# Convolved projections computed channel-major from raw weights, and four output chunks split in two parts, in a decoder layer

**Trace summary.** How to read it: one execution, slowest core, us unless ns; L and a number is a source line. 1 busy time by engine, 2 the same in 40 slices (tenths; PEclk the granted TensorE clock), 3 DMA queues, 4 the chain that set the end, 5 groups by cost and what they waited for, 6 DMA issues and landing times.

```text
span 315.3 us, 4824 instructions; the slowest of 8 cores (295.4 to 315.3 us)
## 1 busy us (share of the span) xinstructions
PE 302.4 (96%) x1742; PEld 212.2 (67%) x1742; DVE 232.1 (74%) x436; ACT 191.8 (61%) x310; POOL 67.3 (21%) x65
## 2 busy tenths in 40 slices
PE   7899997899999999999999999999999999989995
PEld 7445644766586877666768686566866769878874
DVE  4687866875989595968697765859968765588761
ACT  6458679759866654878455566757362765744310
POOL 4801102322070202320232230223225110000001
PEclk9999999888888888888888888889999999999999
DMA  5996998983598684633867475296961549440000
GB/s 121 322 347 189 306 324 303 352 341 135 188 323 286 229 310 162 236 137 131 290 245 266 153 249 185 95 323 243 336 211 51 174 182 305 170 166 2 0 2 33
DMA packets 11743, 66.41 MB, mean 211 GB/s; under 512 B 1928, under 2 KB 2824, under 8 KB 4936
## 3 DMA queue, kind: packets, MB, share of 16 engines
q1 hardware_dynamic: 11432, 66.11, 61.0%
q10 hardware_dynamic: 288, 0.00, 0.0%
HBM read 65.58 MB, written 0.52 MB: 210 GB/s over the span
## 4 chain that ended last, share of the span: by engine, by line
PE 85%; DVE 4%; ACT 3%; DMA 3%; issue 3%; SPq 0%; DVEq 0%; ACTq 0%
PE project L943 31%; PE out_sum L943 20%; PE transposed L916 10%; PE project L949 10%; PE mixed L1020 6%; DMA ring<-w_in_dram 3%; PE decay_logs L1008 2%; PE decay_logs L1149 2%; PE project L1176 1%; ACT high L464 1%; DVE conv L762 1%; DVE low L308 1%; PE out_sum L949 1%; ACT decay L533 1%; ACT conv L507 0%
## 5 line engine op out<-in xcount | busy, mean ns | idle before, releaser
L308 DVE TENSOR_TENSOR low<-ring,high 128x2048 fp32r<-128x2048 f32 (+1 forms) x36 | 76.9, 2155 | 7.0 <-ACT high L464 3.7
L943 PE MATMUL out_sum<-ring,gm 128*128 128x512 f32 x128 | 65.5, 660 | 0.0
L464 ACT ACTIVATE high<-ring 128x2048 fp32r<-128x2048 f32 (+1 forms) x31 | 56.5, 1826 | 2.0 <-DMA ring<-wq_dram 1.2
L943 PE MATMUL project<-high,xh 128*128 128x512 f32 (+1 forms) x128 | 55.0, 430 | 0.7 <-ACT xh L464 0.7
L762 DVE SCALAR_TENSOR_TENSOR conv<-transposed,cw,conv 128x127 f32<-128x127 f32 (+2 forms) x192 | 50.5, 339 | 3.2 <-ACT conv L507 3.2
L943 PE MATMUL project<-low,xh 128*128 128x512 f32 (+1 forms) x128 | 52.5, 410 | 0.0
L431 POOL TENSOR_TENSOR xch<-hsT,dtT 128x512 f32<-128x512 f32 x16 | 19.0, 1188 | 153.0 <-ACT hsT L464 153.0
L943 PEld LDWEIGHTS out_sum<-ring,gm 128*128 128x128 f32 x128 | 26.0, 210 | 27.4 <-issue 26.8
L943 PE MATMUL project<-ring,xT 128*128 128x512 f32 x88 | 42.3, 623 | 1.4 <-DMA ring<-w_in_dram 1.4
L784 DVE TENSOR_TENSOR gm<-transposed,nw 128x512 f32<-128x512 f32 x16 | 11.1, 691 | 38.3 <-PE transposed L916 38.3
L949 PE MATMUL project<-high,xl 128*128 128x512 f32 (+1 forms) x128 | 36.3, 410 | 0.0
(11 more groups left out here) (158 smaller groups left out, 407.9 us busy)
## 6 DMA issues: line engine op xcount, KB each, us to landing
ring<-w_in_dram SPq DMA_DIRECT2D x36, 1024.0 KB, 9.3
ring<-w_out_dram SPq DMA_DIRECT2D x16, 1024.0 KB, 7.0
ring<-wq_dram SPq DMA_DIRECT2D x4, 768.0 KB, 5.6
ring<-wo_dram SPq DMA_DIRECT2D x4, 768.0 KB, 9.4
ring<-w_ffn_dram SPq DMA_DIRECT2D x1, 1024.0 KB, 6.1
ring<-wk_dram SPq DMA_DIRECT2D x1, 768.0 KB, 5.7
ring<-wv_dram SPq DMA_DIRECT2D x1, 768.0 KB, 6.0
ring<-lora_dram SPq DMA_DIRECT2D x1, 512.0 KB, 9.3
```

The lines of the kernel that those rows point to most:

```text
L308: subtract(lo, raw, hi.bitcast(F32), ALU.subtract).then_inc(s_low, 1)
L464: nc.scalar.activation(dst, src, ACT.Copy, **kw).then_inc(done, 1)
L943: ins = mm(dst, x, w, start=start and k == 0, stop=stop and not lows and k == len(terms) - 1)
```

**Timings so far.**

| what | value |
|---|---|
| median of 3 runs | 319.04 us (318.75 to 319.14) |
| the profiled execution's own time | 317.12 us |
| its span, core 0 | 315.3 us |
| spans of cores 0 and 1, mean granted clock | 315.3 and 314.9 us, 0.905 and 0.903 |
| spans of cores 2 to 7, mean granted clock | 295.4 to 299.3 us, 0.993 to 1.000 |
| busy, core 0: PE, DVE, ACT, POOL | 302.4, 232.1, 191.8, 67.3 us |
| TensorE waiting for others, whole span | 12 waits, 9.2 us in all, the longest 1.7 us |
| HBM read | 65.58 MB, 210 GB/s over the span |

**Computes.**

```python
# one core: x is (128, 512); W_in has 8192 gate rows, 8192 hs rows, 1024 B rows, 1024 C rows, 128 dt rows
proj = layernorm(x) @ in_proj_w.T
gate, hBC, dt = proj[:, :8192], proj[:, 8192:8192 + 10240], proj[:, -128:]
hBC = silu(causal_conv_4_taps_along_the_sequence(hBC) + conv_b)     # per channel
hs, B, C = hBC[:, :8192], hBC[:, 8192:9216], hBC[:, 9216:]
dt = clip(softplus(dt + dt_bias), 0, 100)
Y = (C B^T * L(dt)) @ (hs * dt) + hs * D                 # per head, L = lower-triangular decays
g = Y * silu(gate)
out = rmsnorm_by_group(g) * norm_w @ out_proj_w.T        # 8 groups of 1024 channels
x = x + out
# then cross-attention with a context, and a feed-forward layer with adapters, each with a residual
```

**Change tried.** The kinds hs, B and C are no longer split. Each of their 128-column weight pieces becomes the stationary operand against x transposed, so that the product comes out by channel; the copies to `pre` and the transposes of rows go. The hs products from chunk 3 on all go to PJ[0], the gate's to PJ[1]. The out chunks 3, 7, 9 and 11 are split like the gate chunks, and so is their g (`gh`, `gl`). The load order and the order on ScalarE and VectorE are adapted.

```diff
+FINE = [3, 7, 9, 11]
-SPLIT = {"hs": "act", "gate": "act", "B": "act", "C": "act", ...}
-SPLITS = [c for c in CHUNKS if c[0] in SPLIT and c not in START + [("gate", 0), ("hs", 1), ("hs", 2), ("gate", 1)] + [("hs", 3)] + [("hs", t + 3) for t in range(2, NB - 3, BURST)]]
+SPLIT = {"gate": "act", "out": "act", "wk": "act", "wv": "act", "wq": "act", "wo": "vector", "ffn": "vector"}
+SPLITS = [c for c in USES if c[0] == "gate" and c[1] > 1 or c[0] == "out" and c[1] in FINE]
+SPLITS += [c for c in CHUNKS if c[0] in SPLIT and c[0] not in ("gate", "out")]
...
         for t in range(NB):                      # schedule(): order of the loads
             if t + 2 < NB:
                 add("hs", t + 2, True)
-            for kind, i in extra(t):
-                add(kind, i, True)
+            if t - 1 in FINE:
+                chunks.append(("out", t - 1))
             if t >= 1:
                 uses.append(("out", t - 1))
             if t + 1 < NB:
                 add("gate", t + 1, False)
-            if t >= 1:
+            if t >= 1 and t - 1 not in FINE:
                 chunks.append(("out", t - 1))
+            for kind, i in extra(t):
+                add(kind, i, True)
...
             # ScalarE
-            def rows(kind, i):
-                n, u = order(kind, i), unit(kind, i)
-                act.wait_ge(s_used, done(kind, i))
-                if u >= 2:
-                    act.wait_ge(s_preT, u - 1)
-                copy(pre[:, u % 2], PJ[n % 2][:, :], s_pj)
+            def g_high(t):
+                act.wait_ge(s_gm, t + 1)
+                copy(gh[:, :, :], gm[:, :, :], s_gh)
...
             # VectorE
+            def g_low(t):
+                dve.wait_ge(s_gh, FINE.index(t) + 1)
+                tt(gl[:, :, :], gm[:, :, :], gh[:, :, :].bitcast(F32), ALU.subtract).then_inc(s_gl, 1)
...
             # TensorE
-            def project(kind, i, between=None):
-                n = order(kind, i)
-                if n >= 2:
-                    pe.wait_ge(s_pj, n - 1)
-                product(PJ[n % 2][:, :], xT, xh, xl, (kind, i), CH, s_used, between=between)
-
-            def rows_transposed(kind, i):
-                ...
-                transposes(unit_bank(kind, i), pieces(pre[:, u % 2], CPT, 128), s_preT)
+            def gate_product(t, between=None):
+                if t:
+                    pe.wait_ge(s_pj, t)
+                product(PJ[1][:, :], xT, xh, xl, ("gate", t), CH, s_used, between=between)
+
+            def conv_product(kind, i, between=None):
+                ...
+                elif kind == "hs" and i:
+                    pe.wait_ge(s_conv, convolved("hs", i - 1 if i > 3 else 0))
+                w, dst = loaded(kind, i), unit_bank(kind, i)
+                for c in range(CPT):
+                    for k in range(KT):
+                        cols = slice(k * CH + c * 128, k * CH + (c + 1) * 128)
+                        ins = mm(dst[:, c * S:(c + 1) * S], w[:, cols], xT[:, k, :], start=k == 0, stop=k == KT - 1)
+                    if between is not None and c == CPT // 2 - 1:
+                        between()
+                ins.then_inc(s_used, 1)
...
             def g_transposed(t):
                 pe.wait_ge(s_g, t + 1)
-                pe.wait_ge(s_conv, 12 * unit("hs", min(t + 2, NB - 1)) + 12)
-                if t == NB - 1:
+                if t:
                     pe.wait_ge(s_gm, t)
+                else:
+                    pe.wait_ge(s_conv, convolved("hs", 1))
...
             def out_product(t):
-                pe.wait_ge(s_gm, t + 1)
+                if t in FINE:
+                    pe.wait_ge(s_gl, FINE.index(t) + 1)
+                else:
+                    pe.wait_ge(s_gm, t + 1)
                 ...
-                product(OUT[:, :], gm, None, None, ("out", t), D, s_used,
+                product(OUT[:, :], gm, gh, gl, ("out", t), D, s_used,
```

More of the change, by code:

```diff
@@ L49, in schedule @@
 def schedule():
-    project, units, chunks, uses = [], [], [], []
+    units, chunks, uses = [], [], []
     def add(kind, i, unit):
-        project.append((kind, i))
         chunks.append((kind, i))
@@ L77, in schedule @@
     uses += [("out", NB - 1), ("wk", 0)] + wq[:3] + [("wv", 0), wq[3]] + wo + [("lora", 0), ("ffn", 0)]
-    return project, units, chunks, uses
+    return units, chunks, uses
 def extra(t):
@@ L87 @@
 START = [("hs", 0), ("B", 0), ("C", 0)]
-PROJECT, UNITS, CHUNKS, USES = schedule()
-SPLIT = {"hs": "act", "gate": "act", "B": "act", "C": "act", "wk": "act", "wv": "act", "wq": "act", "wo": "vector", "ffn": "vector"}
-SPLITS = [c for c in CHUNKS if c[0] in SPLIT and c not in START + [("gate", 0), ("hs", 1), ("hs", 2), ("gate", 1)] + [("hs", 3)] + [("hs", t + 3) for t in range(2, NB - 3, BURST)]]
+UNITS, CHUNKS, USES = schedule()
+SPLIT = {"gate": "act", "out": "act", "wk": "act", "wv": "act", "wq": "act", "wo": "vector", "ffn": "vector"}
+SPLITS = [c for c in USES if c[0] == "gate" and c[1] > 1 or c[0] == "out" and c[1] in FINE]
+SPLITS += [c for c in CHUNKS if c[0] in SPLIT and c[0] not in ("gate", "out")]
 def high_done(kind, i):
@@ L185, in decoder_layer @@
             decay = sb1("decay", [128, DECAYS, HB, S])
-            pre = sb1("pre", [128, 2, CH])
             conv = sb1("conv", [128, 2, CPT, S])
@@ L196, in decoder_layer @@
             gm = sb1("gm", [128, CPT, S])
+            gh = sb1("gh", [128, CPT, S], F32R)
+            gl = sb1("gl", [128, CPT, S], F32R)
             ss = sb1("ss", [128, NB])
@@ L245, in decoder_layer @@
         s_cum, s_seg = sem("cum_stored"), sem("seg_loaded")
-        s_pj = sem("projection_read")
-        s_preT, s_tap, s_conv, s_silu = sem("rows_transposed"), sem("first_tap"), sem("tap_added"), sem("conv_silu")
+        s_pj = sem("gate_read")
+        s_tap, s_conv, s_silu = sem("first_tap"), sem("tap_added"), sem("conv_silu")
         s_cb, s_cbm = sem("cb_product"), sem("cb_masked")
@@ L251, in decoder_layer @@
         s_y, s_y1, s_g, s_ss = sem("y_product"), sem("y_added"), sem("gated"), sem("squares")
-        s_gT, s_gm = sem("g_transposed"), sem("g_weighted")
+        s_gT, s_gm, s_gh, s_gl = sem("g_transposed"), sem("g_weighted"), sem("g_high"), sem("g_low")
         s_gs, s_gv, s_gr, s_res = sem("group_squares"), sem("group_variance"), sem("group_root"), sem("residual_added")
@@ L264, in unit @@
             return UNITS.index((kind, i))
-        def order(kind, i):
-            return PROJECT.index((kind, i))
         def done(kind, i):
@@ L320, in unit_bank, with convolved @@
         def unit_bank(kind, i):
-            return T0 if kind == "hs" else (Y if kind == "B" else OUT) if i == 0 else T1
+            if kind == "hs":
+                return {1: T0, 2: T1}.get(i, PJ[0])
+            return (Y if kind == "B" else OUT) if i == 0 else T1
         def q_bank(kv):
             return PJ[0 if kv == 1 else 1]
+        def convolved(kind, i):
+            return 12 * unit(kind, i) + 12
         def cb_bank(n):
@@ L489, in _ @@
             nc.scalar.activation(e[:, :], e[:, :], ACT.Exp).then_inc(s_exp0, 1)
-            def rows(kind, i):
-                n, u = order(kind, i), unit(kind, i)
-                act.wait_ge(s_used, done(kind, i))
-                if u >= 2:
-                    act.wait_ge(s_preT, u - 1)
-                copy(pre[:, u % 2], PJ[n % 2][:, :], s_pj)
             def first_tap(kind, i):
                 u, tile = unit(kind, i), unit_tile(kind, i)
-                act.wait_ge(s_preT, u + 1)
+                act.wait_ge(s_used, done(kind, i))
                 if kind == "hs" and i >= 2:
@@ L516, in gate @@
             def gate(t):
-                n = order("gate", t)
                 act.wait_ge(s_used, done("gate", t))
@@ L520, in gate @@
                     act.wait_ge(s_g, t)
-                nc.scalar.activation(sg[:, :], PJ[n % 2][:, :], ACT.Silu).then_inc(s_pj, 1)
+                nc.scalar.activation(sg[:, :], PJ[1][:, :], ACT.Silu).then_inc(s_pj, 1)
             def hs_rows(t):
@@ L544, in kq_ready @@
                 copy(dst, src[0:XD, :].rearrange("p (h s) -> p h s", s=S), s_kqTe)
-            rows("hs", 0)
             act.wait_ge(s_par, 32)
             first_tap("hs", 0)
-            rows("B", 0)
             first_tap("B", 0)
@@ L552, in _ @@
             copy(dtT[:, :].rearrange("p (u k j) -> p k u j", k=4, j=4), T1[:, 0:NH].rearrange("p (k u j) -> p k u j", k=4, j=4), s_dtT)
-            rows("C", 0)
+            first_tap("C", 0)
             silu("hs", 0)
-            first_tap("C", 0)
-            rows("hs", 1)
+            first_tap("hs", 1)
             silu("B", 0)
             hs_rows(0)
-            first_tap("hs", 1)
             silu("C", 0)
@@ L562, in _ @@
             decays(0)
-            rows("hs", 2)
             decays(1)
@@ L576, in _ @@
                         first_tap(kind, i)
[L577 to L582, removed]
+                if t - 1 in FINE:
+                    g_high(t - 1)
                 for b in late[1:2]:
                     decays(b)
```

(62 more changed lines are left out.)

**Effect.** Faster: a run takes 8.4% less time than it did.

The changed kernel took 292.72 us (median of 4, 292.45 to 293.88), the kernel before beside it 319.09 us (median of 4, 318.75 to 321.61): ratio 0.9165, 95% interval 0.9112 to 0.9218. Measured again, it took 292.68 us (median of 7) against 300.72 us (median of 17): ratio 0.973, interval 0.9702 to 0.9758. The two comparisons differ in the kernel before: in its first profiled execution (317.12 us) two cores ran for about half the span at a granted clock of 0.81, and the four executions timed with it took as long as others on record with such cores (318.65 to 321.15 us), while in sixteen of the seventeen later ones no core had such a stretch.

A forecast was written before the change was run, and what follows sets the result against it. TensorE was taken to set the pace, busy all the time between 80 and 200 us. 319.0 us less 2.8 us of its work and 1.2 us of early waiting gave 315.0 us, range 309.5 to 319.3 us.

The forecast's parts named there:

- TensorE's work: Convolution and out chunks on TensorE: eleven unsplit +5.7 us, nine raw -4.3 us, four out -4.2 us; net about -2.8 us.
- the sum's first term: Whole kernel: the time before the change, 319.0 us, from which the forecast savings were subtracted.
- no more than the four wide ones: Raw convolution chunk, weights stationary: sixteen 128-column products take about 4.25 us, against 4.20 us raw, weight loads hidden.
- The waiting: Early, from 38.58 us and in TensorE's small gaps up to 60 us: lighter ScalarE work saves 1.2 us.
- neither is the bound in the middle: Middle of the kernel: ScalarE and VectorE do not bound it, so most of their saved work is worth nothing.
- The rival: Granted clock: more four-pass work stretches the low level by 35 us, adding 6.7 us, to about 321.7 us; slower: 0.15.

**Why the prediction was wrong.**

The prediction was 315.0 us, from 319.0 us less 2.8 us of TensorE's work and 1.2 us of its waiting; 292.7 us was measured, outside its range. The direction was right, the base was not, and the term for the work came out right in part by luck.

**The main cause of the measured -26.4 us is the granted clock of the kernel before, which accounts for about 18.4 us; the change itself is worth 8.0 us.** In the profiled execution of the kernel before (317.12 us) core 0 ran at a granted clock of 0.81 from 55 to 214 us and ended at 315.3 us, while cores 2 to 7, at the whole clock, ended at 295.4 to 299.3 us. The four executions behind its 319.09 us have no clock by core on record, but their times (318.75 to 321.61 us) are those of executions with such a pair of cores. In seventeen later executions of that same kernel, sixteen without such a stretch, the median was 300.72 us; the changed kernel beside it took 292.68 us. In the four executions of the changed kernel in the first comparison no core fell.

The step that failed is thus the sum's first term: "319.0 us" was taken as the base, with the low stretch in it, as if the changed kernel would run through the same stretch, and the clock was considered only as a way to a slower time. The table of spans by core told beforehand what hung on it: six of eight cores ended 16 to 20 us earlier, so the time stood or fell with one pair of cores. Where a pair of cores did fall, a forecast of this kind comes near: the changed kernel with idle copies added on ScalarE, 293.6 us at the whole clock, took 314.0 us in its one execution with a fallen pair, beside 318.65 us and more for the kernel before.

**TensorE's work.** The step said that the eleven chunks that were split cost 0.52 us each without their transposes, that nine raw ones lose their transposes, and that four out chunks save 1.05 us each, net -2.8 us. Measured on the cores at the whole clock, its busy time went from 281.2 to 278.2 us, -3.0 us. That these agree is in part luck, as the terms were those of the low clock and one was missing. At the whole clock a chunk in two parts takes 2.80 us (3.15 at 0.81) and a raw one 3.43 (4.20), so a split saves 0.63 us and not 1.05. With the weights as stationary operand a raw chunk takes 3.57 us (4.27 at 0.81, where 4.25 was forecast from the 1.07 us of four narrow products). The step called this "no more than the four wide ones"; it is 0.14 us more, 2.8 us over twenty chunks, which the sum left out. With the whole-clock prices the same sum is 11 x (3.57 - 2.80) + 9 x (3.57 - 3.43) - 20 x 0.44 - 4 x 0.63 = -1.6 us; where the other 1.4 us of the measured 3.0 lies is open.

**The waiting.** The step gave 1.2 us, all of it early, and nothing in the middle, since "neither is the bound in the middle". TensorE's idle time on the cores at the whole clock fell from 15.7 to 11.5 us: from 7.3 to 5.1 us before 80 us, from 2.1 to 0.1 us between 80 and 200 us, and not at all after that (6.3 us in both). So 4.2 us was gained where 1.2 was forecast, half of it in the middle, which was put at nothing. The step was read from core 0, which at 0.81 is busy for 40.00 of every 40 us there and hides the waits of the others. On a core at the whole clock the transposes waited four times, 3.2 us in all, for ScalarE's copy of rows, behind roundings of whole chunks. It took both, the roundings and the copies. With only the roundings and subtractions of hs, B and C left out and the copies kept, TensorE was not idle at all between 80 and 200 us, and 12.8 us in all, but its work grew by 5.5 us and the kernel took 302.8 us. With the changed kernel's ScalarE loaded up to 191 us again, as before the change, but no copies of rows, it took 293.6 us and TensorE was idle no longer than without. VectorE's relief was not tested by itself. In the traces it is the smaller part: five of the six whole-clock cores of the kernel before have one wait of 1.3 us for VectorE's taps, near 60 us, that is gone after the change, against the 3.2 us for the copies.

**The parts of the 8.0 us**, at the whole clock: the convolved chunks raw, with x stationary, +2.1 us; weights as stationary operand, without copies and transposes and with the new banks and orders, -6.5 us (302.8 to 296.3 us); the four split out chunks, -3.6 us (296.3 to 292.7 us). More split out chunks do not help: with twelve TensorE is busy just as long but VectorE, at 243 us, makes it wait, and the kernel took 306.2 us.

**The rival** was a low stretch made longer by more raw f32 work, to 321.7 us. It did not come in the comparison, where no core of the changed kernel fell. With the eleven chunks of hs, B and C raw, still with x stationary, the fallen pairs had a mean clock of 0.908 over 323.9 us, by an estimate 157 us at 0.81, as long as in the kernel before (158 us by the same sum), so in that run more raw work did not stretch it. The changed kernel did fall once in eleven executions, to 334.34 us, with one pair at a mean of 0.82 over 332.1 us, which by the same estimate is some 316 us at 0.81, twice the usual length. But the kernel before has such pairs too, at 0.83 to 0.84 in three executions of 331 to 333 us, so this is not tied to the changed work. Without split out chunks the changed kernel fell twice in four executions, to 317.2 and 317.7 us.

**What stays open** is what makes a pair of cores fall. Thirteen minutes apart on the same chip, the kernel before had a fallen pair in 6 of 7 executions and then in 1 of 17, so the moment changes the odds at least as much as the kernel. The altered kernels ran in the same two series: 8 of 14 executions with a fallen pair in the first, 1 of 17 in the second. On another chip it was 7 of 7 for the kernel before and 1 of 4 for the changed one with idle copies. Counted by pairs in the two series in which falls were common, it is 29 of 56 for the kernel before and 11 of 72 for the altered ones. That the altered kernels fall less often is thus likely; which of their traits would do it is not shown. The Trainium skill, in "TensorE: Matmul & The Clock Gate", Part 1, tells of a peak-current limiter at 13/16 of the clock, which is 0.8125 and agrees with the 0.81 of these rows; it has the limiter take a whole die and hold while the dense load lasts, and there the traces differ: single pairs of cores fell, came back after some 160 us with TensorE still busy all the time, and in many executions none fell.

**What to carry to other kernels.**

Before a base time is used, look at the span and the granted clock of every core: if the slowest ones are at a lower clock, the base is theirs, and a second price, from the whole-clock cores, has to be worked out beside it. Read rows for the sum from a whole-clock core, since a slow TensorE hides its waits for the other engines. A short dependent step that goes through a busy in-order queue (product, copy, transpose) costs its own duration and also the waits behind that queue, here 3.2 us; they go when the queue is emptied or when the step is removed. More relief for TensorE is then bounded by the engine that makes its operands, here VectorE.

**What the runs showed of the hardware.**

- The low clock came to neighbouring cores in pairs (0 and 1, 2 and 3, 4 and 5, 6 and 7), from one pair to all four. Most such pairs had a mean of 0.89 to 0.91 over the span, with one stretch at 0.81 of about 155 to 160 us in the two traces that hold one; some pairs had 0.82 to 0.84 and times of 331 to 334 us. 0.81 is neither of the clock's levels of 1.2 and 2.4 GHz; 0.81 of 2.4 GHz is 1.94 GHz.
- Products of high and low parts gain less from the clock than raw f32 ones: twelve took 3.15 us at 0.81 and 2.80 us at the whole clock, a factor of 0.89, where a raw chunk went from 4.20 to 3.43 us, 0.82.
- An f32 chunk costs 3.43 us as four products of 512 columns and 3.57 us as sixteen of 128 columns with a weight load for each of 32 records: 24 more loads cost 0.14 us.
- A wait of TensorE can cost more than itself: after 4 us with 0.21 us of work, the granted clock was 0.51 from 216 to 222 us, the level of 1.2 GHz, and a chunk of 2.75 us took 5.25 us (the kernel with twelve split out chunks, core 4).
